# Two masked attentions: the mask of the first pass moved from a TensorE product to VectorE's maximum

### What does this kernel compute?

```python
scores = jnp.einsum('bqhd,bkhd->bhqk', q, k) / np.sqrt(HD)
scores = jnp.where(masked, -1e9, scores)        # 256 x 256 for each batch, the same for all heads
attn = softmax(scores, axis=-1)
out = jnp.einsum('bhqk,bhkd->bhqd', attn, v)
x = x + tanh(gate) * (out @ wo)
```

### Which lines change?

For the integer and the boolean attention the first pass no longer has mask products: each half of a slot is one matmul. `v_max` takes four `tensor_tensor_reduce` instructions in place of one `tensor_reduce`. Each adds the mask (bf16, in SBUF) to one head's scores in PSUM, scales by -1, writes the result back in place, and accumulates the minimum, starting from 2^120, into that head's column of `neg_max`. The wait for the mask goes from TensorE to VectorE, and GpSimd now waits until VectorE has drained the last first pass of a batch before it overwrites that mask. The second pass keeps its mask products.

```diff
--- before.py
+++ after.py
@@ -1414,8 +1414,6 @@
             pe.wait_ge(*self.keys_spread[g // 2](64 * (b + 1)))
         if g == 0 and qt == 0:
             pe.wait_ge(*self.scores_drained(n))
-            if self.kind != "causal":
-                pe.wait_ge(*self.mask_q(b + 1))
         self.t_fill_scores(pe, n)
         q, keys = self.m.q[:, s, g, qt * P:(qt + 1) * P], self.m.k_own[:, s, g, :, :]
         if self.kind == "causal" and qt == 0:
@@ -1433,11 +1431,9 @@
             return
         for pair in range(2):
             out = k.scores[:, 2 * slot + pair, :]
-            nc.tensor.matmul(out.rearrange("p (i s) -> p i s", i=2), k.ident_bf[:], self.masks(s, 0, qt),
-                             start=True, stop=False)
             ins = nc.tensor.matmul(out, self.m.q[:, s, g, qt * P:(qt + 1) * P],
                                    self.m.k_own[:, s, g, 2 * pair:2 * pair + 2, :].rearrange("p i s -> p (i s)"),
-                                   start=False, stop=True)
+                                   start=True, stop=True)
         ins.then_inc(self.scores_full.sem, 1)
 
     def t_pass2(self, pe, b, s, g, kt):
@@ -1656,11 +1652,22 @@
     def v_scale(self, dve, b):
         self.k.ln_vector_scale(dve, self.src[:, bass.ds(b * TPB, TPB), :], TPB, self.rstd, self.normed, b + 1)
 
-    def v_max(self, dve, use, g, qt):
+    def v_max(self, dve, b, s, use, g, qt):
 
         k, nc = self.k, self.k.nc
         n, slot = use
+        if g == 0 and qt == 0 and self.kind != "causal":
+            dve.wait_ge(*self.mask_q(b + 1))
         dve.wait_ge(*self.scores_full(n + 1))
+        if self.kind != "causal":
+            apart(dve, k)
+            scores = k.scores[:, 2 * slot:2 * slot + 2, :].rearrange("p a (i s) -> p (a i) s", i=2)
+            for i in range(GH):
+                ins = nc.vector.tensor_tensor_reduce(
+                    out=scores[:, i, :], in0=scores[:, i, :], in1=self.m.mask[:, s, 0, qt, :], scale=-1.0,
+                    scalar=2.0 ** 120, op0=ALU.add, op1=ALU.min, accum_out=self.m.neg_max[:, qt, i, g:g + 1])
+            ins.then_inc(self.scores_drained.sem, 1)
+            return
         if self.kind == "causal" and qt == 0:
             scores = k.scores[:, 2 * slot, :].rearrange("p (i s) -> p i s", i=GH)
         else:
@@ -1725,7 +1732,7 @@
 
         def maxima(g, qt):
             if st.leads:
-                self.v_max(dve, st.maxima(g, qt), g, qt)
+                self.v_max(dve, b + 1, 1 - s, st.maxima(g, qt), g, qt)
 
         maxima(0, 0)
         maxima(0, 1)
@@ -1772,7 +1779,7 @@
             if g == 2:
                 self.v_keys(dve, 1, 0, 6)
             for qt in range(TPB):
-                self.v_max(dve, self.first_maxima(g, qt), g, qt)
+                self.v_max(dve, 0, 0, self.first_maxima(g, qt), g, qt)
         self.v_max_t(dve, 0, 3)
         self.v_split(dve, 0, self.m.q[:, 1], 1, 11, 4)
         self.v_step(dve, order, 0, 0)
@@ -1920,12 +1927,12 @@
                 nc.gpsimd.memset(self.m.k_own[:, s].bitcast(F32), 0.0).then_inc(self.cleared.sem, 1)
         for b in range(2):
             k.ln_pool(pool, order, TPB, self.stats, self.rstd, b + 1)
-            self.g_masks(pool, b, b, self.scores_full(0), self.probs_full(0))
+            self.g_masks(pool, b, b, self.scores_drained(0), self.probs_full(0))
         with nc.gpsimd.Fori(0, (B - 2) // 2) as i, order.turns(i, (B - 2) // 2, 2):
             for s in range(2):
                 b = 2 * i + s
                 k.ln_pool(pool, order, TPB, self.stats, self.rstd, b + 3)
-                self.g_masks(pool, b + 2, s, self.scores_full(Step(b).scores), self.probs_full(16 * (b + 1)))
+                self.g_masks(pool, b + 2, s, self.scores_drained(Step(b).scores), self.probs_full(16 * (b + 1)))
```

### What does the profiler show before the change?

The page is one execution under the profiler, slowest core; times in us unless marked ns, Lnnn a source line. Parts: engine busy times, 40 slices in busy tenths (PEclk is TensorE's granted clock), DMA queues, the critical chain, the costliest instruction groups (busy, mean ns, idle before and its releaser), DMA issues.

```text
span 1934.8 us, 34363 instructions
## 1 busy us (share of the span) xinstructions
PE 1737.5 (90%) x12030; PEld 1339.1 (69%) x12030; DVE 924.8 (48%) x2437; ACT 885.2 (46%) x1940; POOL 170.5 (9%) x188
## 2 busy tenths in 40 slices
PE   6999988999779999999997999978999579996998
PEld 4888865666556666666665999955666346765887
DVE  3422535555445555555553323245555345555675
ACT  3344424555346766666664344424555325543222
POOL 2100031110111000000000000031111100002000
PEclk8999989999889999999998999988999879997999
DMA  6000002110400000000000000010101011111000
GB/s 207 1 1 0 28 11 50 51 39 23 166 1 4 4 1 2 3 3 3 0 4 25 1 1 0 1 22 23 31 21 28 15 22 24 24 35 53 1 0 22
DMA packets 33512, 46.08 MB, mean 24 GB/s; under 512 B 5092, under 2 KB 29688, under 8 KB 31880
## 3 DMA queue, kind: packets, MB, share of 16 engines
q1 hardware_dynamic: 33416, 44.78, 8.0%
HBM read 30.73 MB, written 1.05 MB: 16 GB/s over the span
## 4 chain that ended last, share of the span: by engine, by line
PE 63%; ACT 14%; issue 10%; DVE 10%; POOL 1%; DMA 1%; ACTq 0%; DVEq 0%; SPq 0%; POOLq 0%
PE probs_ps L762 13%; ACT shared L2264 6%; PE scores L1492 5%; PE scores L750 4%; PE scores L752 4%; PE scores L751 4%; PE probs_ps L1456 4%; PE probs_ps L1459 4%; PE mixed L1472 4%; ACT attn_work L2287 3%; PE scores L1436 3%; PE scores L1438 3%; DVE shared L2210 2%; PE scores L2096 2%; PE misc L2137 2%
## 5 line engine op out<-in xcount | busy, mean ns | idle before, releaser
L762 PEld LDWEIGHTS probs_ps<-w_down,shared 128*128 128x128 f32 x2560 | 301.5, 193 | 8.5 <-issue 0.8
L762 PE MATMUL probs_ps<-w_down,shared 128*128 128x128 f32 x2560 | 303.4, 276 | 0.0
L1668 DVE TENSOR_REDUCE attn_neg_max<-scores 128x4 f32<-128x1024 f32 (+1 forms) x192 | 217.0, 1132 | 136.6 <-PE scores L1438 97.2
L1801 ACT ACTIVATE shared<-probs_ps 128x512 f32<-128x512 f32 (+1 forms) x384 | 195.6, 560 | 113.1 <-PE probs_ps L1459 109.6
L938 DVE SCALAR_TENSOR_TENSOR x<-probs_ps,comb,x 128x128 f32 (+1 forms) x384 | 108.2, 345 | 286.7 <-PE probs_ps L762 284.9
L1055 ACT ACTIVATE shared<-scores,l_small 128x512 f32<-128x512 f32 x256 | 169.8, 691 | 162.8 <-PE scores L752 162.1
L2264 ACT ACTIVATE shared<-scores,wide_neg_max 128x384 f32<-128x384 f32 x256 | 151.8, 593 | 158.8 <-DVE wide_neg_max L2199 120.5
L1459 PE MATMUL probs_ps<-attn_q,attn_k_own 128*128 128x256 f32 (+1 forms) x768 | 194.1, 363 | 0.0
L750 PE MATMUL scores<-attn_q,attn_k_own 128*128 128x512 f32 x384 | 161.9, 422 | 13.2 <-DVE attn_q L839 4.2
L2199 DVE TENSOR_REDUCE wide_neg_max<-scores 128x1 f32<-128x384 f32 x256 | 130.7, 552 | 77.6 <-PE scores L2098 77.5
L752 PE MATMUL scores<-attn_q,attn_k_own 128*128 128x512 f32 x384 | 154.6, 403 | 0.0
(11 more groups left out here) (240 smaller groups left out, 2705.3 us busy)
## 6 DMA issues: line engine op xcount, KB each, us to landing
attn_k_own<-attn_work SPq DMA_DIRECT2D x192, 64.0 KB, 2.0
w_up<-in_l_up SPq DMA_DIRECT2D x6, 1024.0 KB, 10.9
w_down<-in_l_down SPq DMA_DIRECT2D x4, 1024.0 KB, 12.8
attn_work<-in_l_mask SPq DMA_DIRECT2D x8, 512.0 KB, 3.9
attn_ctx<-in_ctx_t SPq DMA_DIRECT2D x24, 128.0 KB, 2.4
attn_w<-in_l_w SPq DMA_DIRECT2D x1, 2048.0 KB
xnt<-in_ctx_t SPq DMA_DIRECT2D x2, 512.0 KB, 6.0
y<-in_ctx_n SPq DMA_DIRECT2D x2, 512.0 KB, 7.2
```

Of the source, the lines that this page charges most:

```text
L762: ins = nc.tensor.matmul(k.probs_ps[:, e % 2, t * P:(t + 1) * P], k.shared[:, e % 2, f * CW + t * P:f * CW + (t + 1) * P], k.w_down[:, e, ...
L1668: nc.vector.tensor_reduce(self.m.neg_max[:, qt, :, g], scores, AX.X, ALU.max, negate=True).then_inc(self.scores_drained.sem, 1)
L1801: nc.scalar.activation(out, scores, ACT.Exp, scale=float(1 / np.sqrt(HD))).then_inc(self.probs_drained.sem, 1)
```

### How long did it take before?

| | |
|---|---|
| time, median of 3 | 1933.17 us (1932.56 to 1938.51) |
| profiled execution: time / span | 1937.24 us / 1934.8 us |
| busy: TensorE, VectorE, ScalarE, GpSimd | 90%, 48%, 46%, 9% |
| mean granted TensorE clock | 0.957 of full speed |
| mask products of the first pass (L1436) | 256, from 280.4 to 1505.1 us |
| chain that ended last, by engine | PE 63%, ACT 14%, issue 10%, DVE 10% |

### What was expected?

TensorE's own order was taken to bound the kernel, with VectorE then taking over the front of a step. Fourteen steps gave -4 us and two first batches +8 us, sum +4 us: 1937 us, range 1913 to 1963 us.

### Faster or slower?

The edit saved 0.94% of the run time.

The changed kernel takes 1917.84 us (median of 4, 1914.49 to 1920.41) where the kernel before took 1935.84 us beside it: a ratio of 0.9906, 95% interval 0.9879 to 0.9933. That is 18 us less; the spans of the two profiled executions differ by 19.9 us.

What follows compares the result with a forecast made beforehand.

Steps and rivals of the forecast that it cites:

- The bound and what leaves: In an integer step, TensorE's own order bounds; twelve mask products, 2.8 us, leave before the key projection, reachable near 391.2 us.
- The price of a head: On VectorE, each of four masked instructions takes 0.475 us, a maximum 2.07 us, 0.85 us more than before.
- five maxima and the other work: Front of a step on VectorE: 10.35 us of maxima plus 2.0 us of other work free the key projection at 392.35 us.
- the forecast's own sum for a step: Up to the query projection: key projection possible at 392.35 us, then 4.7 us and one maximum, 399.1 us instead of 399.43 us.
- A smaller term: Between key and query projections: projection, split and key addition follow in series, 4.7 us, before one maximum.
- That the price decides: Time is steep in the head's price: about 1911 us at 0.415 us a head, near 1959 us at 0.55 us.
- six maxima in series in a step: In a step on VectorE: six maxima stand in series, so the kernel's time is steep in the head's price.
- The first batches: First batch of each attention, no second pass to hide behind: 8 x 0.85 us less 2.7 us idle, twice, +8 us.
- the 2.7 us of idle time: In each attention's first batch: idle time of 2.7 us, subtracted from the eight maxima's added 8 x 0.85 us.

### Why was the prediction wrong?

The forecast was 1937 us, no clear change: fourteen steps 4 us shorter in all, two first batches 8 us longer. The kernel became 18 us faster. The main cause: in the steps TensorE's mask products leave the path, and VectorE's four masked minima, at 0.38 us a head, are short enough that they give little of it back. The fourteen steps became 21.5 us shorter in the trace, and the two first batches 6 us longer.

- **The bound and what leaves: right in kind, too large in size.** The forecast saw TensorE's own order as the bound and took 2.8 us of products off the path to a step's key projection. With the products gone and VectorE's work unchanged the kernel took 1909.2 us, 26.5 us less than before, and a middle step lost 2.2 us of its 3.7 us of products. Only in the last step, which has no projections, did nearly all count (3.6 us). In the middle steps the rest came back as TensorE's waiting for VectorE and ScalarE: 4.8 us from 375 to 450 us, where the kernel before had 0.8 us.
- **The price of a head: the step that failed.** The forecast started from 0.415 us for a two-input instruction of this size and added a read of the accumulator after ScalarE's pattern, where the next instruction starts a whole duration later. It came to 0.475 us a head and 2.07 us a maximum. On VectorE the next head starts at the same moment as the read: 0.38 us a head, 1.48 us a maximum. So five maxima and the other work end before TensorE comes to the key projection (at 412.2 us, against 413.99 us), not after it; the forecast's own sum for a step, with 1.48 us put in, gives 2.0 us of gain (391.2 + 4.7 + 1.48 us against 399.43 us) where it had 0.3 us. Middle steps measured 1.8 us (integer) and 1.55 us (boolean). A smaller term was off too: from the key projection's start to the maximum behind it both traces have 4.3 us (393.87 to 398.15 us before, 413.99 to 418.27 us after), not 4.7 us.
- **That the price decides: right, and shown.** With idle memsets that made a maximum 0.38 us dearer, 1.86 us, the kernel took 1950.1 us, 32 us more than the changed one and 14 us more than before. By the traces the two first batches were then 13 us longer than before and the fourteen steps together 1.4 us. So at the forecast's price of 2.07 us the kernel would have been slower than before, not equal to it. Its reason, six maxima in series in a step, was not right: in the integer attention's step three of them count (1.2 us), in the boolean's two to three (1.0 us). The integer step still grew by some 3 us; 1.7 us of it lie in what TensorE did at a lower granted clock (its query projection took 3.35 us in place of 2.00 us), which the forecast did not have.
- **The first batches: near in size by luck.** The forecast had 8 us for the two together, from eight maxima in series in each that cost VectorE 0.85 us more. The loss was 6 us, though a maximum became only 0.26 us dearer. Nearly all of it, 5.4 us by the chain, is TensorE's projections for the next batch: 1.98 us each before, 3.13 and 2.96 us after in the integer attention, 3.77 and 3.49 us in the boolean one. The mean granted clock in the integer one was 0.64 to 0.70 of full speed from 285 to 300 us, where it had been 0.96 to 1.00. With the products kept and four heads on VectorE all four projections stayed at 1.98 us; the batches then lost 1.2 and 2.8 us, by VectorE's series. With the products gone and VectorE as before three of the four took 3.7 us, and the batches lost 1.4 and 0.2 us. With the first batch alone put back the kernel took 1910.9 us, 7 us less than the changed one.
- **The clock: a term that the forecast did not have.** With 1.48 us put in, its sum would be 28 us of gain in the steps and nothing lost in the first batches (8 x 0.26 us, less than the 2.7 us of idle time that it set against them); 18 us were measured. Most of the difference lies where the clock was lower than before: the first batches, and the three steps that gained only 0.1 to 0.2 us (granted clock 0.93, 0.73 and 0.93 in place of 1.00, 0.84 and 1.00). No run held the clock up with the rest unchanged, so this share is read from the lengths of the projections alone.
- **Left open.** The traces account for 15.5 us (21.5 less 6.0) of their 19.9 us in the part that was changed. Of the other 4.4 us, 2.7 us lie in the first step of the causal attention, whose code is the same: 23.9 us at a mean granted clock of 0.86 before, 21.2 us at 1.00 after. With the products gone and with four heads beside the products that step took 23.9 us again, so it isn't a gain to count on; why the clock differed there stays open. The remaining 1.7 us are spread over unchanged stages.

### What carries over to other kernels?

Before an engine's work is priced per instruction, look for how close two of that very kind follow each other on that engine: a pattern taken from another engine was 25% too dear here, and it decided the sign. Work moved to an engine beside the path is nearly free up to the slack of the step, so compare its length with that slack: at 1.48 us a maximum the integer attention's step gained 1.8 us, at 1.86 us it lost 1.4 us, and more than half of that loss of ground lay in TensorE's lower clock. So when work is taken from TensorE, look at the granted clock of what is left on it. What a removed product is worth is at most its share of the chain in that step (2.2 of 2.9 us in a middle step, 3.6 of 3.8 us in the last), not its count times its interval; and a stretch that runs without the other work, here the first batch, needs a sum of its own.

### What did the runs show of the hardware?

- VectorE's read of an accumulator (0.14 us) costs no time of its own when the next head follows: that one starts at the same moment (418.61 us for both), and heads of 128x256 out of PSUM into PSUM, with a bf16 mask from SBUF, follow each other every 0.38 us. With a memset behind it, the memset began 0.11 us after the read (405.56 to 405.67 us). The Trainium skill, page "VectorE: DVE Perf Modes", section "Two Vector instructions with no wait between them", says that an operation that writes out its accumulator is two instructions, the main one and a read; the trace agrees (512 of each).
- A 128x128 memset on VectorE took 0.165 us, and pushed the next head back by 0.13 us (0.51 us from head to head in place of 0.38 us).
- Taking work away from TensorE lengthened the integer attention's first batch: with the mask products gone and nothing added, it took 20.5 us instead of 19.1 us. The mean granted clock was 0.56 and 0.54 of full speed from 285 to 290 and from 295 to 300 us, where the kernel before had 0.96 and 1.00, and the two projections of eight matmuls took 3.68 and 3.73 us there instead of 1.98 us each.
- The granted clock differed between repeats of one step. The eight matmuls of the query projection took 1.99 to 2.00 us in four of the changed kernel's five middle steps of the integer attention and 2.89 us in the fifth; with dearer heads they took 3.35 to 3.48 us in four and 1.99 us in one.
